# First projection from x as it lands, with the mean taken off at the eviction, and the other statistics from tokens on partitions

## The edit

The first subblock's x tiles are cast to bf16 with the `norm1` weight as they land, 11 of them on ScalarE and 5 on VectorE (`DVE_CAST`), and the first four units of the projection run tile by tile into four banks while x comes in. The mean is no longer subtracted ahead: TensorE makes the sums of w1 times wv over the features (`c_sum`, 16 matmuls of two columns for each of the 16 weight tiles), and the eviction adds mean times the negative sum before it multiplies by the scale. The units of this stage go round seven banks. The row statistics of the first subblock are taken from the PSUM sums directly on all partitions. The squares and sums of the second subblock and `nb_sums` are gone; new inputs `xTok` and `xNBTok` hold x with tokens on rows, and VectorE takes mean and variance with `bn_stats` and `bn_aggr`: 16 tiles in the first projection, and 32 tiles of 512 KB in steps 1 to 10 of the gate and up stage (`nb_tiles`). Their rows go to DRAM and come back broadcast. The weight loads 2 to 4 wait for x tiles 7, 11 and 15, and the chunk steps (`STARTS`) shift by one at the front.

```diff
-STARTS = [3, 6, 9, 12, 14, 16, 19, 21]
+STARTS = [4, 7, 10, 12, 14, 16, 19, 21]
...
-    return u % 4 if u < 32 else (u - 32) % 6
+    return [0, 1, 2, 3, 6, 4, 5][u % 7] if u < 32 else (u - 32) % 6
...
+def unit_ahead(u):
+
+    return max(w for w in range(u) if unit_bank(w) == unit_bank(u))
...
+DVE_CAST = [2, 5, 8, 11, 14]
+NCA = NK - len(DVE_CAST)
...
+def st_tiles(e):
+
+    return [e] if e < 4 else [2 * e - 4, 2 * e - 3] if e < 10 else []
...
+def nb_tiles(j):
+
+    return range(0) if j < 1 or j > 10 else range(4 * j - 4, 4 * j) if j < 3 else range(3 * j - 1, 3 * j + 2)
...
-        def nb_sums(c):
-
-            buf = xc[xc_buf[c]]
-            E.wait_ge(u_ev, u_units(c))
-            for k in range(NK):
-                if k % 4 == 0:
-                    E.wait_ge(xc_in[xc_buf[c]][k // 4], 16 * xc_use[c])
-                E.matmul(ps[6][:, :], ones_bf[:, :], buf[:, k * L:(k + 1) * L], start=k == 0, stop=k == NK - 1)
-            for k in range(NK):
-                E.wait_ge(nsq_rdy, NK * c + k + 1)
-                mm = E.matmul(ps[7][:, :], ones_bf[:, :], sqr[k % 8], start=k == 0, stop=k == NK - 1)
-                if k < NK - 1:
-                    mm.then_inc(nsq_mm, 1)
-            mm.then_inc(u_mm, 1)
...
+        def c_sum(e, wt):
+
+            for k in range(NK):
+                mm = E.matmul(ps[7][:, 2 * e:2 * e + 2], wt[:, k * 128:(k + 1) * 128], w1n[:, 2 * k:2 * k + 2],
+                              start=k == 0, stop=k == NK - 1)
+            mm.then_inc(c_mm, 1)
...
         E.wait_ge(ones_set, 1)
+        E.wait_ge(w1_set, 1)
+        first = [weights(w_p3(0, e)) for e in range(2)]
+        for e in range(2):
+            c_sum(e, first[e])
         for k in range(NK):
+            if k in DVE_CAST:
+                E.wait_ge(h1_dve, dve_casts(k))
+            else:
+                E.wait_ge(h1_rdy, act_casts(k))
+            for u in range(4):
+                mm = E.matmul(ps[unit_bank(u)][:, :], first[u // 2][:, k * 128:(k + 1) * 128],
+                              h1_pl[k][:, u % 2 * 512:(u % 2 + 1) * 512], start=k == 0, stop=k == NK - 1)
+                if k == NK - 1:
+                    mm.then_inc(p_mm, 1)
             square_sum(k, 4, k == 0, k == NK - 1)
-        x_sum(0)
+        E.wait_ge(c_rd, 2)
+        x_sum()
 
         for s in range(NSUB):
 
-            for e in range(NK):
+            for e in range(2 if s == 0 else 0, NK):
                 wt = weights(w_p3(s, e))
+                if s == 0:
+                    if e == 2:
+                        E.wait_ge(m_rdy, 1)
+                    E.wait_ge(c_rd, e)
+                    c_sum(e, wt)
                 for q in range(2):
                     u = 64 * s + 2 * e + q
-                    if u >= 4:
-                        E.wait_ge(p_ev, u - 3 if s == 0 else u - 5)
+                    if u in (5, 6):
+                        E.wait_ge(var_rdy, u - 4)
+                    elif u >= 7:
+                        E.wait_ge(p_ev, unit_ahead(u) + 1)
                     for k in range(NK):
-                        if e == 0 and q == 0:
-                            E.wait_ge(h1_rdy, NK * s + k + 1)
+                        if s == 1 and e == 0 and q == 0:
...
                 for q in range(2):
                     u = 64 * s + 32 + 2 * d + q
-                    if s == 0 and d == 0:
-                        E.wait_ge(p_ev, u - 3)
-                    elif s == 0 and d == 2:
-                        E.wait_ge(row_cp, 2)
-                    else:
-                        E.wait_ge(p_ev, u - 5)
+                    E.wait_ge(p_ev, unit_ahead(u) + 1)
                     for e in range(NK):
                         if d == 0:
                             E.wait_ge(v_rdy, 32 * s + 2 * e + q + 1)
                         mm = E.matmul(ps[unit_bank(u)][:, :], wt[:, e * 128:(e + 1) * 128],
                                       v_pl[e][:, q * 512:(q + 1) * 512], start=e == 0, stop=e == NK - 1)
...
-                if s == 0 and j in STARTS[:NCH]:
-                    if j == STARTS[0]:
-                        E.wait_ge(bs_ev, 1)
-                    nb_sums(STARTS.index(j))
+                if s == 0 and j == STARTS[0]:
+                    E.wait_ge(bs_ev, 1)
                 if s == 0 and j - 1 in STARTS:
                     u_pair(STARTS.index(j - 1), 1)
...
-        def mean_of(s):
+        def mean_of_first():
             for q in range(2):
-                cc = s * TS + q * 512
-                E.wait_ge(sm_mm, 2 * s + q + 1)
+                cc = q * 512
+                E.wait_ge(sm_mm, q + 1)
                 mm = E.tensor_single_scalar(m_bc[:, cc:cc + 512], ps[6 + q][:, :], INV_D, AL.mult)
             mm.then_inc(m_rdy, 1)
             E.drain()
 
-        M, Q = tm[:, 0:8], tm[:, 8:16]
+        def norms_of_first():
+
+            for q in range(2):
+                cs = slice(q * 512, (q + 1) * 512)
+                E.tensor_tensor(rowQ[:, cs], m_bc[:, cs], m_bc[:, cs], AL.mult)
+                E.drain()
+                if q == 0:
+                    E.wait_ge(hsq_mm, NK)
+                E.scalar_tensor_tensor(r_bc[:, cs], ps[4 + q][:, :], INV_D, rowQ[:, cs],
+                                       AL.mult, AL.subtract).then_inc(var_rdy, 1)
+                E.drain()
+                E.tensor_scalar(rr1_bc[:, cs], r_bc[:, cs], 1.0 + 1e-6, 1e-11, AL.mult, AL.add)
+                E.drain()
+                E.reciprocal(rr1_bc[:, cs], rr1_bc[:, cs]).then_inc(rr_dve, 1)
...
+        def token_sums(out, tile):
+
+            E.bn_stats(out[:, 0:6], tile[:, 0:512])
+            return E.bn_stats(out[:, 6:12], tile[:, 512:1024])
+
...
         def nb_var_of(c):
 
-            E.wait_ge(u_mm, u_units(c) + 1)
-            E.tensor_single_scalar(nbm, ps[6][:, :], INV_D, AL.mult)
-            E.drain()
-            E.tensor_tensor(pT[0], nbm, nbm, AL.mult)
-            E.drain()
-            E.scalar_tensor_tensor(nbr, ps[7][:, :], INV_D, pT[0], AL.mult, AL.subtract).then_inc(u_ev, 1)
-            E.drain()
-            E.tensor_single_scalar(nbr, nbr, 1e-5, AL.add)
-            E.drain()
-            E.reciprocal(nbr, nbr)
+            E.drain()
+            for i in range(4):
+                E.bn_aggr(tm[:, 32 + 2 * i:34 + 2 * i], nbst[:, 96 * c + 24 * i:96 * c + 24 * i + 24])
+            E.drain()
+            E.tensor_copy(nbtm[c][:, 0:4], tm[:, 32:40:2])
+            E.tensor_single_scalar(nbtm[c][:, 4:8], tm[:, 33:40:2], 1e-5, AL.add)
+            E.drain()
+            E.reciprocal(nbtm[c][:, 4:8], nbtm[c][:, 4:8])
...
 
-            E.wait_ge(u_mm, u_units(c) + (1 if c < NCH else 0) + g + 1)
+            E.wait_ge(u_mm, u_units(c) + g + 1)
+            if c < NCH and g == 0:
+                E.wait_ge(nb_in, 32 * (c + 1))
             cc = (c % NCH) * L
             mb, rb = (nbm, nbr) if c < NCH else (m_bc[:, cc:cc + L], r_bc[:, cc:cc + L])
             E.scalar_tensor_tensor(upl[2 * g], mb, smc(C_BS + 2 * g), ps[6][:, :], AL.mult, AL.add)
             E.scalar_tensor_tensor(upl[2 * g + 1], mb, smc(C_BS + 2 * g + 1), ps[7][:, :],
                                    AL.mult, AL.add).then_inc(u_ev, 1)
             E.drain()
-            if c < NCH:
-                E.wait_ge(nb_root, c + 1)
             E.tensor_tensor(upl[2 * g], upl[2 * g], rb, AL.mult)
-            E.tensor_tensor(upl[2 * g + 1], upl[2 * g + 1], rb, AL.mult)
...
         for k in range(NK):
             E.wait_ge(x0_in[k], 16)
-            if k == 0:
-                continue
-            E.tensor_tensor(accS, x0[0] if k == 1 else accS, x0[k], AL.add)
-            E.drain()
-            if k % 2 == 1 and k < 9:
-                decay_part(k // 2)
+            if k in DVE_CAST:
+                E.tensor_single_scalar(h1_pl[k], x0[k], vp[:, 16 + k:17 + k], AL.mult).then_inc(h1_dve, 1)
+            if k >= 1:
+                E.tensor_tensor(accS, x0[0] if k == 1 else accS, x0[k], AL.add)
+                E.drain()
         E.sem_inc(acc_rdy, 1)
-        mean_of(0)
-        for k in range(NK):
-            h1_sub(0, k)
-            if k == 8:
-                token_var(0)
-        E.wait_ge(bc_in, 32)
+        for e in range(2):
+            c_read(e)
+        mean_of_first()
+        norms_of_first()
...
                         E.wait_ge(v_rdy, n - 1)
-                    E.tensor_tensor(t5[q], ps[unit_bank(u)][:, :], rr1_bc[:, cc:cc + 512],
-                                    AL.mult).then_inc(p_ev, 1)
+                    if s == 0:
+
+                        E.scalar_tensor_tensor(t5[q], m_bc[:, cc:cc + 512], negc[:, e:e + 1],
+                                               ps[unit_bank(u)][:, :], AL.mult, AL.add)
+                        E.drain()
+                        if e == 0:
+                            E.wait_ge(rr_rdy, q + 1)
+                        E.tensor_tensor(t5[q], t5[q], rr1_bc[:, cc:cc + 512], AL.mult).then_inc(p_ev, 1)
+                    else:
...
-                        E.tensor_copy(accS, xl[0]).then_inc(st_acc, 1)
```

(208 more changed lines are left out.)

104 lines of the change are left out of this document (51 added, 53 removed).

## The computation

```python
xn = _layernorm(x)                                  # (x - m) / sqrt(v + 1e-5), x: (4, 4096, 2048) f32
# s: a complex linear recurrence over time with 256 states
Bu = einsum('btd,nd->btn', xn, gamma * B)           # real and imaginary
h_t = A * h_(t-1) + Bu_t                            # complex, |A| and angle from nu_log, theta_log
s = H_re @ C_re.T - H_im @ C_im.T + D * xn
# g: a routed block
routed = sigmoid(xn @ w_router + b_router) > 0.5
h = xn + (rmsnorm(xn, norm1_w) @ wv + bv) @ wo      # wv, wo: 2048 x 2048
h2 = rmsnorm(h, norm2_w)
mlp = (silu(h2 @ w_gate) * (h2 @ w_up)) @ w_down    # 2048 -> 5632 -> 2048
g = silu(where(routed, h + mlp, xn))
out = x + s * g
```

## Where the time went without the edit

| | before |
|---|---|
| measured time | 2598.84 us median of 3 (2595.22 to 3118.33) |
| profiled execution, its own time | 2597.71 us |
| its span on the slowest core | 2596.2 us |
| PE busy | 2520.2 us (97%), 11602 matmuls |
| PEld (weight load) busy | 1132.7 us (44%) |
| DVE busy | 989.0 us (38%) |
| ACT busy | 390.3 us (15%) |
| POOL busy | 203.5 us (8%) |
| granted TensorE clock, mean | 0.991 |
| PE share of the chain that ended last | 93% |

### One profiled run, no edit

How to read it: one execution, slowest core, us unless ns; L and a number is a source line. 1 busy time by engine, 2 the same in 40 slices (tenths; PEclk the granted TensorE clock), 3 DMA queues, 4 the chain that set the end, 5 groups by cost and what they waited for, 6 DMA issues and landing times.

```text
span 2596.2 us, 30091 instructions; the slowest of 8 cores (2582.5 to 2596.2 us)
## 1 busy us (share of the span) xinstructions
PE 2520.2 (97%) x11602; PEld 1132.7 (44%) x11602; DVE 989.0 (38%) x1521; ACT 390.3 (15%) x534; POOL 203.5 (8%) x373
## 2 busy tenths in 40 slices
PE   2899999999999999999999999999999999999998
PEld 0344444444444444444444444444444444444443
DVE  4435567533444556322235564211001001144444
ACT  3432323122222000000001110000000000000000
POOL 0000000011100011000000000000000000000000
PEclk9899999999999999999999999999999999999999
DMA  8679987896555555666668876644444444377773
GB/s 211 131 145 192 198 194 150 183 166 102 83 85 86 81 90 98 140 148 151 138 117 198 195 185 150 134 77 74 81 73 77 78 74 81 65 150 152 153 154 98
DMA packets 104876, 333.39 MB, mean 128 GB/s; under 512 B 11936, under 2 KB 28320, under 8 KB 104608
## 3 DMA queue, kind: packets, MB, share of 16 engines
q0 software_dynamic: 65424, 195.06, 46.1%
q1 hardware_dynamic: 35856, 123.82, 16.0%
q10 hardware_dynamic: 3456, 12.58, 1.8%
HBM read 492.87 MB, written 33.57 MB: 203 GB/s over the span
## 4 chain that ended last, share of the span: by engine, by line
PE 93%; DMA 3%; SPq 1%; DVE 1%; ACT 1%; issue 0%; POOL 0%; DVEq 0%; ACTq 0%; POOLq 0%
PE ps L455 23%; PE ps L432 23%; PE ps L399 22%; PE ps L366 9%; PE ps L343 8%; PE ps L298 4%; PE ps L463 2%; DMA arena<-xT 2%; SPq L1104 1%; PE ps L278 1%; DMA arena<-wst 1%; PE ps L309 1%; DVE arena L555 0%; ACT arena L966 0%; PE ps L312 0%
## 5 line engine op out<-in xcount | busy, mean ns | idle before, releaser
L432 PE MATMUL ps<-arena 128*128 128x512 bf16 x2816 | 623.8, 380 | 2.5 <-DMA arena<-wst 2.5
L399 PE MATMUL ps<-arena 128*128 128x512 bf16 x2816 | 622.1, 379 | 0.0
L455 PE MATMUL ps<-arena 128*128 128x512 bf16 x2816 | 618.2, 379 | 0.0
L811 DVE TENSOR_TENSOR arena<-arena,ps 128x512 bf16<-128x512 f32 x176 | 120.6, 687 | 829.6 <-PE ps L432 821.4
L432 PEld LDWEIGHTS ps<-arena 128*128 128x128 bf16 x2816 | 275.8, 98 | 335.7 <-issue 5.9
L399 PEld LDWEIGHTS ps<-arena 128*128 128x128 bf16 x2816 | 275.7, 98 | 332.1
L455 PEld LDWEIGHTS ps<-arena 128*128 128x128 bf16 x2816 | 275.5, 98 | 332.2
L1224 POOL DMA_DIRECT2D arena<-wst x336 | 179.2, 534 | 2244.8 <-PE ps L399 570.3
L1024 ACT ACTIVATE arena<-ps 128x512 f32<-128x512 f32 x176 | 105.0, 597 | 1110.6 <-PE ps L399 1110.6
L343 PE MATMUL ps<-arena 128*128 128x512 bf16 x1024 | 232.5, 385 | 15.4 <-ACT arena L933 15.4
L343 PEld LDWEIGHTS ps<-arena 128*128 128x128 bf16 x1024 | 100.8, 99 | 145.4 <-issue 28.6
(11 more groups left out here) (160 smaller groups left out, 1191.2 us busy)
## 6 DMA issues: line engine op xcount, KB each, us to landing
arena<-wst POOLq DMA_DIRECT2D x336, 512.0 KB, 5.6
arena<-xT SPq DMA_DIRECT2D x136, 512.0 KB, 6.7
hspill<-arena SPq DMA_DIRECT2D x32, 512.0 KB, 11.0
arena<-hspill SPq DMA_DIRECT2D x32, 512.0 KB, 5.2
out<-arena SPq DMA_DIRECT2D x32, 512.0 KB, 4.1
arena<-xNB POOLq DMA_DIRECT2D x16, 512.0 KB, 12.9
arena<-xT POOLq DMA_DIRECT2D x16, 512.0 KB, 12.3
rr_bc<-hspill ACTq DMA_DIRECT2D x16, 512.0 KB, 6.9
```

The lines of the kernel that those rows point to most:

```text
L399: mm = E.matmul(ps[bank][:, :], wg[:, k * 128:(k + 1) * 128], h2_pl[k][:, q * 512:(q + 1) * 512], start=k == 0, stop=k == NK - 1)
L432: mm = E.matmul(ps[bank][:, :], wu[:, k * 128:(k + 1) * 128], h2_pl[k][:, q * 512:(q + 1) * 512], start=k == 0, stop=k == NK - 1)
L455: mm = E.matmul(ps[b0 + q][:, :], wd[:, i * 128:(i + 1) * 128], ff_pl[j][:, q * 512:(q + 1) * 512], start=j == 0, stop=j == FFC - 1)
L811: E.tensor_tensor(ff_pl[j][:, q * 512:(q + 1) * 512], t5[q], ps[2 * gu_pair(s, 2 * j + q) + 1][:, :], AL.mult).then_inc(ff_rdy, 1)
```

## Forecast, written ahead of the run

TensorE, busy for 97% of the span, was taken to bound the kernel. Head 38, later sums 2 and neighbour's sums 33, less 9 us of new waits, gave 64 us saved: 2535 us, range 2512 to 2562.

## Timing with the edit

Slower: a run takes 0.53% more time than it did.

| | before | after |
|---|---|---|
| measured time | 2598.84 us | 2611.87 us |
| single executions behind the ratio | 2595.22, 2598.84 us | 2609.32, 2610.28, 2611.87 us |
| ratio, 95% interval | | 1.0053 (1.003 to 1.0075) |
| span of the profiled execution | 2596.2 us | 2608.7 us |
| PE busy | 2520.2 us (97%) | 2490.4 us (95%) |

The kernel became slower by half a per cent where 64 us less were forecast.

A forecast was written before the change was run, and what follows sets the result against it.

The forecast's parts named there:

- I put 9 us of new TensorE waits there: Gate and up stage: fetching 32 token tiles, 16 MB, over some 140 us adds 9 us of TensorE waits.
- The rival to the forecast: Gate and up stage, steps 1 to 12: token and chunk loads starve weight ring, 10 us a step; 2645 us, no own chance.
- The head: 38 us forecast: Kernel start through first projection: four units run while x lands, projection ends near 162 instead of 200.1 us, 38 saved.
- 57 forecast: Head: x complete at about 51 us, the first four units done at 53, the mean at 57 us.
- 97 + 6 forecast: First projection: the 28 units after the mean take 97 us, and the column sums cost 6 us.
- forecast: 162: First projection ends near 162 us, with 2 us of wait for the first eviction included.
- 33 forecast: Neighbour's sums, busy 14.5 + 18.2 us with 2.9 us idle, go from TensorE; 33 us saved.
- the 73 us that the forecast had gained: Gains before new waits: 38 us head, 2 us square and x sums after that stage, 33 us neighbour's sums.

## Review

### Why the prediction was wrong

**The main cause.** The 32 token tiles of the gate and up stage made VectorE stand for 115.6 us in 24 waits, and the evictions (its reading of finished matmul results) and the chunk outputs that TensorE needs came behind these waits in VectorE's program. TensorE waited 49 us for VectorE and 7 for a late weight tile, and paid some 11 us more at half clock behind the waits. With the tiles and the mean and scale rows made from them still transferred, but VectorE reading resident data instead, the kernel took 2568.4 us where the change took 2620.3 beside it, 52 us less. With no token loads at all it took 2544.5 us (one execution), where the change had taken 2611.9 and the kernel before 2598.8.

**The failed step: "I put 9 us of new TensorE waits there".** This term of the sum is the step that failed. The mechanism was named, both as DMA that is already full and as VectorE standing in front of tiles, but the size of 9 us was derived from no row. A size could have been had from the trace of before. Steps 1 to 10 last 10 x 13.8 = 138 us, so a tile of 512 KB is wanted every 4.3 us. The chunk loads issued at 584 us in that trace and the weights already held DMA at 0.9 to 1.08 from 560 to 620 us, and from 560 to 800 us loads of the same 512 KB took 12.9 us (chunks) and 14.9 us (weights), median, from issue to landing. With two buffers that is an estimate of one tile every 6.5 to 7.5 us, too slow for 4.3:

```profile
arena<-wst POOLq DMA_DIRECT2D x25, 512.0 KB, 14.9
arena<-xNB POOLq DMA_DIRECT2D x16, 512.0 KB, 12.9
```

In the change a tile took 10.7 us (median) from issue to landing, and the 32 were worked through between 558 and 789 us, one in 7.2 us. The price was 53.6 us of added waits and 9.7 of half clock, 63 us in place of 9. These 54 us and the 21 us missing in the head, below, are 75 of the 77 us between a forecast gain of 64 and a span 12.5 us longer.

The supply was short whatever VectorE did: with VectorE freed, the 32 tiles were still issued from 537 to 762 us, one in 7.2 us, at a DMA share of 0.99. Whether more buffers would have helped behind 640 us, where the change left DMA idle for a third of the time, no run tried.

**The rival to the forecast was the wrong one.** It had the loads starve the weight ring, 10 us a step, and gave 2645 us. Weights were late by 6.9 us in the change; even with VectorE freed and DMA at 0.99, TensorE waited 17.6 us for weights. The wait went through the engine between, and the runs showed two layers of it: with VectorE reading the mean and scale rows but no longer the tiles, only some 20 us came back (2589 to 2593 us). In part these were two late weight tiles, 16 us; the rest came from the rows, queued behind the next tiles, for which VectorE now waited up to 17 us.

**The head: 38 us forecast, 17 had.** The mean was known at 55 us (57 forecast). Where nothing was waited for, a pair of units took 6.91 us and its column sum 0.40, which is 102 us for 14 of them (97 + 6 forecast). Missing was one term: each column sum (TensorE's sum of a weight tile, needed for the mean) writes the PSUM bank from which VectorE reads the last one, and waits for that read. The read stands in VectorE's program behind two to four evictions and up to four statistics, and in three places also behind two reciprocals of 3.3 us each or, once, the aggregates and the angle reduction in eight pairs of small instructions. That ties TensorE to VectorE, and the seven banks of the units cannot help: waits of 11.4, 4.2 and 4.0 us, and 5 us at half clock behind them. With all but the first two reads left out the projection ended at 160.95 us (forecast: 162, measured in the change: 183.4) and the kernel took 2583 to 2590 us. VectorE's busy time per unit (two passes of 0.75 and 0.69 us against TensorE's 3.45) shows nothing of this; what counts is the longest stretch of VectorE's program between two reads. The Trainium skill, PSUM — Partial Sum Buffer, section "PSUM bank collisions raise a hardware error", says that two engines may not touch one bank in the same partitions at once, even in other columns; by it the wait could not simply be dropped. No run here shows a collision: the run without the reads took reads and wait away together.

**What was right.** The matmuls of ones in the gate and up stage had occupied 34 us (33 forecast). With the token loads left out, and VectorE's statistics taken from resident data, the kernel was about 54 us faster than the kernel before. The reads of the column sums cost some 25 us more; the two were not tried together, but their sum of 79 us is near the 73 us that the forecast had gained before it took off its 9. The terms of the gain were sound, and both misses are waits between engines.

### What to carry to other kernels

Before work moves from the engine that sets the time to one that is idle, lay it against that engine's program order: what does the busy engine wait for that now stands behind the new instruction, and behind what the new instruction itself waits for? That VectorE was idle for 60% of the span says nothing about where it stands when TensorE needs it. For data fetched just in time, divide the stretch by the number of tiles, and compare with the time from issue to landing of transfers of that size in the same stretch, divided by the number of buffers; here 4.3 us wanted against 12.9 / 2 us, both readable ahead. Small results that a later step needs should not queue behind bulk loads of the step after it.

### What the hardware showed that was not expected

On one chip, executions of the kernels with the new head often had a pair of neighbouring cores slower by some 25 to 30 us. The windows of core 4 and then core 1 in one such execution of the kernel with the neighbour's statistics put back (PE, PEld, DVE, ACT, POOL busy, granted clock, DMA share, GB/s), and a run of eight matmuls of each core:

```profile
200.00:220.00 20.00, 20.00 (x78) 8.30 (x77) 9.23 (x10) 3.26 (x3) 1.06 (x2) 0.81 0.62 119
...
200.00:220.00 20.00, 20.00 (x94) 9.07 (x93) 14.02 (x15) 6.62 (x6) 1.43 (x3) 1.00 0.88 214
```

```profile
201.76 2.27 PE L434 MATMUL ps<-arena 128*128 128x512 bf16 x8
...
200.86 1.89 PE L434 MATMUL ps<-arena 128*128 128x512 bf16 x8
```

TensorE is busy throughout on both, but cores 4 and 5 are granted 0.81 from about 112 to 272 us, and core 4 does 78 matmuls where core 1 does 94. This is neither half nor full clock, and no mix of the two: windows of 1 and 2 us show 0.81 as well, and one run of eight is as long as the next. In an execution of the kernel with the tiles unread, cores 2 and 3 had it at the same place, and cores 6 and 7 from about 712 to 873 us, again for 160 us. Each time it began within ten microseconds of matmuls starting again behind a wait of 4 or 9 us; on the other cores the same waits brought nothing of the kind.

Ten executions of the kernel with the statistics put back had cores with a longer span and a mean clock of 0.981 to 0.984 instead of 0.991 to 0.995 seven times, two of them on all four cores of a die; 25 of the kernel before beside it had it twice in a comparable form (spans of 2633 and 2659 us for one pair). Eight executions of two kernels with the same head on another chip never had it. So on that one chip it went with the new head, but the head alone does not bring it; what sets it off stays open. The Trainium skill, TensorE: Matmul & The Clock Gate, section "Seeing it yourself", tells of a peak-current limiter that takes a whole die to 13/16 of the clock, 0.81, once three of its cores run dense matmuls, and holds it while they do. The number agrees; here it could take one pair of a die alone, and it ended while the matmuls went on.
